# Mixing stage of an audio tower: experts in row and column halves of the array, two output matmuls, a shifted scan

### Which function is being tuned?

```python
h = _L0_tok_ref(x, ...)                       # three scan layers, pairs of positions averaged between them
# S5, on u = layernorm(h)
Lambda_bar = jnp.exp(Lambda * Delta)
B_bar = ((Lambda_bar - 1.0) / Lambda)[:, None] * B_tilde
Bu = jnp.einsum('ph,blh->blp', B_bar, u.astype(B_bar.dtype))
_, xs = jax.lax.associative_scan(_binop, (Lam, Bu), axis=1)
ys = 2.0 * jnp.einsum('hp,blp->blh', C_tilde, xs).real
h = h + ys + D * u
# experts (E = 32, hidden 16), on xf = layernorm(h)
idx = jnp.argmax(xf @ router_w.T + router_b, axis=-1)
hid = relu(jnp.einsum('nd,ndh->nh', xf, W1[idx]) + b1[idx])
h = h + relu(jnp.einsum('nh,nhd->nd', hid, W2[idx]) + b2[idx])
```

### What was edited?

- An expert tile holds 8 experts of one batch instead of 4 of both, so there are 4 tiles instead of 8. `up` becomes a pair of matmuls, one for each batch, in the row halves of the array (64 rows each), into two banks; `down` a pair in its column halves (64 columns each), into the two halves of one bank. The mask matmul is a pair as well, on 32 rows each. Each batch has its own hidden bank, so the next `up` waits for both rectifies of the one before.
- The S5 output is two matmuls instead of four: GpSimd first adds the turned products into `re` and `nim`, and the factor 2 sits in the tables.
- The scans and the turning back of a chunk move to the start of the next step, and `finish` a step later.
- The tables are made on VectorE and ScalarE in group 0's preparation, before the first layer's scans. The contraction of the very last quarter of the layers (three fills) runs inside step 0 of the mixing stage, into three banks.

The diff, cut to its core:

```diff
@@ -38,7 +38,7 @@
 TOK = 124
 NTOK = W0 // TOK
 E_FFN, H_FFN = 32, 16
-EXP_PER_TILE = P // (2 * H_FFN)
+EXP_PER_TILE = P // H_FFN
 TILES = E_FFN // EXP_PER_TILE
 COLD = -1e30
 TWO_PI = 6.283185307179586
...
@@ -551,20 +558,20 @@
                 mm(dst, mean_w, sq).then_inc(s["var"], 1)
 
             def drive(c):
-
                 pe.wait_ge(A["u"], c + 1)
+                mm(bank_v, b_re, uA)
+                mm(bank_x, b_im, uA).then_inc(A["bu"], 1)
+
+            def open_y(c):
+
                 if not known_below(c, 1):
                     pe.wait_ge(A["h"], c)
-                mm(bank_v, b_re, uA)
-                mm(bank_x, b_im, uA).then_inc(A["bu"], 1)
                 mm(bank_y, s5_diag, uA, stop=False).then_inc(A["du"], 1)
 
             def output(c):
-                pe.wait_ge(A["qpool"], 2 * c + 2)
-                pe.wait_ge(A["qdve"], 2 * c + 2)
-                for i, (wt, at) in enumerate(((c_re2, 0), (c_im2n, 1), (c_re2n, 3), (c_im2n, 2))):
-                    last = mm(bank_y, wt, q[at], start=False, stop=(i == 3))
-                last.then_inc(A["y"], 1)
+                pe.wait_ge(A["turned"], 2 * c + 2)
+                mm(bank_y, c_re, re, start=False, stop=False)
+                mm(bank_y, c_im, nim, start=False).then_inc(A["y"], 1)
 
             def route(half, c):
                 pe.wait_ge(B["u"], c + 1)
@@ -579,69 +586,82 @@
                 pe.wait_ge(B["pick"], 5 * c + 5)
                 for j in range(NTOK):
                     last = nc.tensor.transpose(bank_vb[:, TOK * j:TOK * (j + 1)],
-                                               cold_rows[0:TOK, 2 * E_FFN * j:2 * E_FFN * j + P], eye[0:TOK, 0:TOK])
+                                               cold_rows[0:TOK, P * j:P * (j + 1)], eye[0:TOK, 0:TOK])
                 last.then_inc(B["coldT"], 1)
 
             def up(half, c, k):
-                if k >= 2 or not known_below(c, 1):
-                    pe.wait_ge(B["relu"], TILES * c + k - 1)
-                mm(bank_h[k % 2], w1[:, P * k:P * (k + 1)], uB[half], stop=False)
+
+                if k or not known_below(c, 1):
+                    pe.wait_ge(B["relu"], 2 * (TILES * c + k))
+                for b in range(2):
+                    at = slice(D * b, D * (b + 1))
+                    nc.tensor.matmul(bank_h[b], w1[at, P * k:P * (k + 1)], uB[half][at, :],
+                                     start=True, stop=False, tile_position=(D * b, 0))
                 if k == 0:
                     pe.wait_ge(B["copied"], 2 * c + 2)
-                mm(bank_h[k % 2], expand[:, k, :], coldT, start=False).then_inc(B["hid"], 1)
+                for b in range(2):
+                    at = slice(D * b, D * b + E_FFN)
+                    last = nc.tensor.matmul(bank_h[b], expand[at, k, :], coldT[at, :],
+                                            start=False, stop=True, tile_position=(D * b, 0))
+                last.then_inc(B["hid"], 1)
+
+            def open_o(c):
+                pe.wait_ge(B["copied"], 2 * c + 2)
+                if not known_below(c, 1):
+                    pe.wait_ge(B["fin"], c)
+                mm(bank_o, b2, hot, stop=False)
 
             def down(c, k):
-                if k == 0:
-                    if not known_below(c, 1):
-                        pe.wait_ge(B["fin"], c)
-                    mm(bank_o, b2, hot, stop=False)
-                pe.wait_ge(B["relu"], TILES * c + k + 1)
-                mm(bank_o, w2[:, P * k:P * (k + 1)], hid[k % 2], start=False, stop=(k == TILES - 1)).then_inc(B["down"], 1)
+
+                pe.wait_ge(B["relu"], 2 * (TILES * c + k + 1))
+                for b in range(2):
+                    last = nc.tensor.matmul(bank_o[D * b:D * (b + 1), :], w2[:, D * k:D * (k + 1)], hid[k % 2][b],
+                                            start=False, stop=(k == TILES - 1), tile_position=(0, D * b))
+                last.then_inc(B["down"], 1)
 
             def step(half, i):
                 a, y, b, e = [stage(i, lag) for lag in range(4)]
+                other = 1 - half
                 if a is not None:
                     center(A, a, bank_x)
                 if b is not None:
                     center(B, b, bank_xb[:, 0:W0])
                 if e is not None:
-                    up(1 - half, e, 0)
-                    up(1 - half, e, 1)
+                    up(other, e, 0)
+                if known_below(i, 1):
+                    last_fill(0)
                 if a is not None:
                     variance(A, a, bank_v, sqA)
                 if b is not None:
                     variance(B, b, bank_vb[:, 0:W0], sqB)
+                if known_below(i, 1):
+                    last_fill(1)
+                    last_fill(2)
                 if e is not None:
+                    open_o(e)
                     down(e, 0)
-                    up(1 - half, e, 2)
-                    down(e, 1)
-                    up(1 - half, e, 3)
+                    up(other, e, 1)
                 if y is not None:
                     output(y)
-                if e is not None:
-                    down(e, 2)
-                    up(1 - half, e, 4)
                 if a is not None:
                     drive(a)
-                if e is not None:
-                    down(e, 3)
-                    up(1 - half, e, 5)
                 if b is not None:
                     route(half, b)
                 if e is not None:
-                    down(e, 4)
-                    up(1 - half, e, 6)
-                    down(e, 5)
-                    up(1 - half, e, 7)
-                    down(e, 6)
+                    up(other, e, 2)
+                if a is not None:
+                    open_y(a)
+                if e is not None:
+                    down(e, 1)
+                    up(other, e, 3)
+                    down(e, 2)
                 if b is not None:
                     turn(b)
                 if e is not None:
-                    down(e, 7)
+                    down(e, 3)
 
             pe.wait_ge(m_load, 16 * N_WEIGHTS)
             pe.wait_ge(m_set, 3)
...
@@ -827,14 +855,15 @@
 
             def copy_cold(c):
                 act.wait_ge(B["coldT"], c + 1)
-                nc.scalar.copy(coldT, bank_vb[0:2 * E_FFN, 0:W0]).then_inc(B["copied"], 1)
-                nc.scalar.activation(hot, bank_vb[0:2 * E_FFN, 0:W0], ACT.Identity, scale=-1.0, bias=1.0).then_inc(B["copied"], 1)
+                nc.scalar.copy(coldT, bank_vb[:, 0:W0]).then_inc(B["copied"], 1)
+                nc.scalar.activation(hot, bank_vb[:, 0:W0], ACT.Identity, scale=-1.0, bias=1.0).then_inc(B["copied"], 1)
 
             def rectify(c, k):
                 act.wait_ge(B["hid"], TILES * c + k + 1)
                 if k >= 2 or not known_below(c, 1):
                     act.wait_ge(B["down"], TILES * c + k - 1)
-                nc.scalar.activation(hid[k % 2], bank_h[k % 2], ACT.Relu, bias=b1[:, k:k + 1]).then_inc(B["relu"], 1)
+                for b in range(2):
+                    nc.scalar.activation(hid[k % 2][b], bank_h[b], ACT.Relu, bias=b1[:, k:k + 1]).then_inc(B["relu"], 1)
 
             def step(half, i):
                 a, _, b, e = [stage(i, lag) for lag in range(4)]
@@ -846,29 +875,18 @@
                     square(B, b, bank_xb[:, 0:W0], sqB)
                 if e is not None:
                     rectify(e, 0)
-                    rectify(e, 1)
                 if a is not None:
                     inverse_std(A, a, bank_v, lnA, rsA)
                 if b is not None:
                     inverse_std(B, b, bank_vb[:, 0:W0], lnB, rsB)
+                if known_below(i, 1):
+                    for j in range(FILLS):
+                        read_z(LAST, 1, TILES_G - 1, j, last_fills[j][:, :])
                 if e is not None:
-                    for k in range(2, TILES):
+                    for k in range(1, TILES):
                         rectify(e, k)
 
-            act.wait_ge(m_small, 16 * N_SMALL)
-            nc.scalar.activation(col[:, 0:1], s5c[:, 2:3], ACT.Exp).then_inc(m_acol, 1)
-            act.wait_ge(m_tab, 1)
-            nc.scalar.activation(col[:, 3:4], col[:, 1:2], ACT.Exp).then_inc(m_acol, 1)
...
+            then(ts(tt0, NSIN, cc(15), None, ALU.mult))
+            then(stt(T1R, COS, cc(14), tt0, ALU.mult, ALU.subtract))
+            then(ts(tt1, NSIN, cc(14), None, ALU.mult))
+            then(stt(T1I, COS, cc(15), tt1, ALU.mult, ALU.add))
+
+            then(nc.vector.memset(DEC, 0.0))
+            ts(DEC.rearrange("p (s t) -> p s t", s=SEQS)[:, :, 1:], COS.unsqueeze(1).broadcast_to([P, SEQS, T3])[:, :, 1:],
+               0.0, cc(3), ALU.mult, ALU.add).then_inc(m_tables, 1)
+
+            layer_bodies(dve, body)
+
+            dve.wait_ge(s_scan, PAIRS * gbase[LAYERS])
+            nc.vector.memset(ones_row, 1.0).then_inc(m_set, 1)
+            nc.vector.memset(eps, 1e-5).then_inc(m_set, 1)
...
             def turn_back(c):
                 dve.wait_ge(A["z"], 2 * c + 2)
```

(130 more changed lines are left out.)

42 lines of the change are left out of this document (11 added, 31 removed).

### Where does the old version spend its time?

How to read it: one execution, slowest core, us unless ns; L and a number is a source line. 1 busy time by engine, 2 the same in 40 slices (tenths; PEclk the granted TensorE clock), 3 DMA queues, 4 the chain that set the end, 5 groups by cost and what they waited for, 6 DMA issues and landing times.

```text
span 6373.7 us, 115806 instructions
## 1 busy us (share of the span) xinstructions
PE 5068.4 (80%) x35437; PEld 2072.7 (33%) x35437; DVE 5961.3 (94%) x4016; ACT 4973.1 (78%) x10250; POOL 5855.3 (92%) x964
## 2 busy tenths in 40 slices
PE   6777777878787878787877777777777777777799
PEld 2333333333333333333333333333333333333354
DVE  7999999999999999999999999999999999999733
ACT  6888888888888888888888888888888888888433
POOL 7999999999999999999999999999999999999411
PEclk8899999898989898989899999999989999999899
DMA  7888778888888888888888888888888888887300
GB/s 239 262 262 261 261 261 262 259 264 259 262 260 262 260 264 259 262 260 263 259 263 263 264 262 258 261 263 261 262 259 263 262 265 263 265 263 265 120 8 10
DMA packets 561477, 1561.79 MB, mean 245 GB/s; under 512 B 172113, under 2 KB 320338, under 8 KB 561170
## 3 DMA queue, kind: packets, MB, share of 16 engines
q1 hardware_dynamic: 561298, 1559.93, 76.0%
HBM read 1469.00 MB, written 90.59 MB: 245 GB/s over the span
## 4 chain that ended last, share of the span: by engine, by line
DVE 44%; issue 24%; PE 16%; POOL 10%; ACT 2%; DMA 2%; DVEq 1%; SPq 0%; ACTq 0%; POOLq 0%
DVE hT L905 43%; POOL u L1102 10%; PE z_bank L412 4%; PE decay L394 4%; PE decay L533 3%; ACT decay L686 2%; PE prep_bank L533 2%; DMA u<-dx_rows 1%; PE z_bank L422 1%; PE z_bank L533 1%; PE prep_bank L493 1%; DVEq L904 1%; PE prep_bank L438 1%; DVE dx L916 1%; ACT z_sb L695 0%
## 5 line engine op out<-in xcount | busy, mean ns | idle before, releaser
L1102 POOL TENSOR_TENSOR u<-u,Bt 128x2976 f32<-128x2976 f32 x896 | 5786.8, 6493 | 166.3 <-DMA u<-dx_rows 164.2
L905 DVE TENSOR_TENSOR_SCAN hT<-decay,u 128x744 f32<-128x744 f32 x3584 | 5770.1, 1684 | 134.5 <-ACT decay L686 111.0
L686 ACT ACTIVATE decay<-decay,a_neg 128x371 f32<-128x371 f32 (+2 forms) x7168 | 3633.5, 555 | 627.6 <-PE decay L394 600.1
L394 PE MATMUL decay<-stk,spread 96*128 96x371 bf16 (+2 forms) x7168 | 1911.9, 355 | 1258.0 <-DVE hT L905 1159.6
L412 PE MATMUL z_bank<-hT,Cst 128*32 128x256 f32 x21504 | 1620.2, 424 | 6.6 <-DVE hT L905 4.3
L394 PEld LDWEIGHTS decay<-stk,spread 96*128 96x128 bf16 x7168 | 448.9, 100 | 2814.0 <-DVE hT L905 2606.6
L695 ACT COPY z_sb<-z_bank 128x512 f32<-128x512 f32 x1344 | 805.9, 600 | 384.9 <-PE z_bank L412 384.0
L412 PEld LDWEIGHTS z_bank<-hT,Cst 128*32 128x32 f32 x21504 | 598.2, 117 | 787.0 <-issue 533.2
L422 PE MATMUL z_bank<-stk,spread 96*128 96x372 bf16 x1341 | 330.1, 361 | 0.0
L493 PEld LDWEIGHTS prep_bank<-tmap,yT 64*128 64x128 f32 x1344 | 207.0, 219 | 134.4 <-issue 134.4
L493 PE MATMUL prep_bank<-tmap,yT 64*128 64x32 f32 (+3 forms) x1344 | 246.6, 308 | 0.0
(11 more groups left out here) (132 smaller groups left out, 2519.2 us busy)
## 6 DMA issues: line engine op xcount, KB each, us to landing
u<-dx_rows SPq DMA_DIRECT2D x3584, 372.0 KB, 4.1
delta_parts<-parts SPq DMA_DIRECT2D x112, 279.0 KB, 6.9
stk<-delta_parts SPq DMA_DIRECT2D x112, 279.0 KB, 5.1
y_rows<-z_sb SPq DMA_DIRECT2D x1792, 12.0 KB
yT<-y_rows SPq DMA_DIRECT2D x112, 192.0 KB, 4.7
dx_rows<-dx SPq DMA_DIRECT2D x112, 186.0 KB, 2.7
xT<-in_x SPq DMA_DIRECT2D x64, 186.0 KB, 4.3
xP<-in_x SPq DMA_DIRECT2D x64, 186.0 KB, 3.9
```

Of the source, the lines that this page charges most:

```text
L394: nc.tensor.matmul(slot[:, e, :, 1:], spread[0:PARTS * QR, TILES_G * q + er // TILES_G, :], src[:, er % TILES_G, :, 1:], start=True, stop= ...
L686: last = nc.scalar.activation(bank, bank, ACT.Exp, scale=a_neg[:, l, c:c + 1])
L905: nc.vector.tensor_tensor_scan(hT[q % 2][:, i * PAIR:(i + 1) * PAIR], pair_slot(p), u[c % RING][:, part * PAIR:(part + 1) * PAIR], 0.0, AL ...
L1102: tt(here, here, Bt[buf][:, :].unsqueeze(1).broadcast_to([P, 2 * HALVES * CHUNK, W0]), ALU.mult).then_inc(s_u, 1)
```

### How long did it take before?

| what | before |
|---|---|
| time, median of 3 runs | 6378.29 us (6377.5 to 6378.56) |
| the profiled execution's own time | 6375.66 us |
| its span | 6373.7 us |
| TensorE (PE) busy | 5068.4 us, 80% |
| VectorE (DVE) busy | 5961.3 us, 94% |
| ScalarE (ACT) busy | 4973.1 us, 78% |
| GpSimd (POOL) busy | 5855.3 us, 92% |
| last scan of the three layers ends | 5966.74 us |
| steps of the mixing stage, 6050 to 6250 us | PE 50.0 busy in each 50 us, DVE 16.9 to 19.2, ACT 17.4 to 18.8, POOL 8.4 to 10.7 |

### What did the forecast say?

The prediction took TensorE to bound the mixing stage behind nearly untouched scan layers. Savings of 98 (full steps), 15 (draining) and 8 (first drive), less 5, made 116 us: likeliest 6262 us, range 6240 to 6295.

### What happened to the run time?

The kernel now needs 1.0% less time.

The change made the kernel faster by 1%: 6312.69 us (median of 4 runs, 6305.18 to 6320.06) against 6378.43 beside it (6377.5 to 6382.07), a ratio of 0.9895 (95% interval 0.9883 to 0.9907). That is 66 us less, where 116 were forecast, and outside the forecast range of 6240 to 6295. The profiled execution took 6317.07 us, with a span of 6315.2; the difference of the two profiled spans is 58.5 us.

What follows compares the result with a forecast made beforehand.

Steps and rivals of the forecast that it cites:

- TensorE bounds a step, and the halves overlap: Mixing stage: TensorE is busy throughout, and two row or column halves run at once, cutting a step from 23.04 us.
- A step of 15.5 us: Mixing stage, one chunk: 14.9 us of TensorE work plus 0.6 for rectifies, instead of 23.04.
- four down pairs priced like one full matmul each: Mixing step, expert tiles: four down slots with overlapping column halves, 2.4 us together.
- ten other full matmuls: Mixing step, TensorE: ten full matmuls besides up and down, at 0.61 us each, 6.1 together.
- The term for the rectifies: Mixing step: up waits for two rectifies of 0.57 us; only the last two lack cover, so 0.6 added.
- the chain through GpSimd: Mixing step: GpSimd's turning, drive, products and pick form a loop of some 13 us, close to the step but shorter.
- The stage as a whole: Mixing stage: 98 us saved by full steps, 15 by draining ones, 8 in front, about 4 lost to lag and longer start chain.
- three draining ones: Mixing stage: three draining steps save about 5 us each, 15 together.
- the first drive: Front of the mixing stage: without the 10 us table chain, the first drive comes some 8 us earlier.
- The chain fits there, late by 1 at most: Group 0: the table chain fits into VectorE's 17.67 us idle before its first scan, delaying it by 1 us at most.
- The layers were taken to be untouched: Three scan layers, filling the span up to 5966.80 us: the change hardly touches them.
- The rival, halves that do not overlap (6391 us): Mixing stage: no overlap gives step 21, stalls by rectifies and GpSimd's chain add 3, making 24 us; slower kernel given 0.02.

### Why the prediction had the direction right and the size wrong

The main cause of the measured gain is the mixing stage, which is bound by TensorE: experts in halves of the array, in half as many tiles, and two output matmuls instead of four cut a step from 23.04 to 16.27 us and the stage from 407.0 to 295.7, by 111. What kept the kernel from gaining that much is the tables' move to the start. It cost 26.9 us before the first scan and 25.8 us inside the scan layers. With the tables put back in front of the mixing stage, and everything else of the change kept, the kernel took 6270.43 us, 103 less than the kernel before measured beside it (the change: 66 less).

- **TensorE bounds a step, and the halves overlap: right.** With the up matmuls over all 128 rows instead of halves, a step took 18.41 us instead of 16.27, the mixing stage 33.5 us more, and the kernel 6349.26 us. Only the row halves of `up` were taken back by themselves; what the column halves of `down` and the two output matmuls gave is read from the rows alone. The row halves agree with the Trainium skill, TensorE: Matmul & The Clock Gate, section "Part 3: Packing small matmuls — row/col tiling", by which matmuls in tiles of different rows or columns run at the same time; here the two halves' records start at most 0.01 us apart.
- **A step of 15.5 us: 16.27 measured.** The forecast added four up pairs with masks (4.3 us), four down pairs priced like one full matmul each (2.4), ten other full matmuls (6.1), routing and transposes (2), and 0.6 for rectifies on ScalarE that TensorE would have to wait for. In the measured step these are 4.4, 3.1, 7.0, 1.8 and 0. The up pairs were priced right (1.08 each, measured 1.09). Two terms were too small: a down pair takes 0.78 instead of 0.61, and the ten others take 0.70 on average (0.82 right behind a pair of masks) instead of 0.61. The term for the rectifies was not needed, nor did the chain through GpSimd stall the step: TensorE was busy for 50 of 50 us. The 0.8 us that remain are 10 us over thirteen steps.
- **The stage as a whole: 98 + 15 + 8 - 4 = 117 forecast, 111 measured.** 98 us were to come from thirteen full steps, 15 from three draining ones, 8 from the first drive, and 4 were to be lost on an added lag. The full steps gave 88 (6.77 each). The first drive came 5.6 us sooner behind the last scan instead of 8, because the first chunk now waits for the load of h: TensorE idled 11.04 us in front of it. What is left, 18 us for the draining steps and the lag together instead of 11, made up part of this.
- **"The chain fits there, late by 1 at most": the step that failed first.** The forecast took 10 us for the table chain from the place where it stood, with GpSimd idle beside it, and laid it into VectorE's 17.67 us of idle time before its first scan. But the row with that idle time names GpSimd as what ended it: GpSimd multiplies there, and four of VectorE's small operations took 6.34 to 6.43 us instead of 0.21 to 0.26. When GpSimd was made to wait for the tables, they took 0.21 to 0.26, the chain 9.6, and the first scan moved from 67.37 to 46.69. So the first scan was late by 26.9 us instead of 1. The Trainium skill states this in SBUF — State Buffer, section "SBUF: two separate sides": VectorE and GpSimd share a pair of ports which one of them holds for a whole instruction; it concerns VectorE operations in a 2-port mode, or with two inputs in SBUF beside a GpSimd operation that reads SBUF. The trace agrees; the layers' scans, with one input in SBUF and one in PSUM, run at 1.68 us beside the same multiplies.
- **The layers were taken to be untouched: the second step that failed.** The forecast had no term for them ("this change hardly touches them"), and they grew by 25.8 us, 22.9 of it in the second layer. That the second layer's part comes from the code ahead of ScalarE's loops, and not from the late start or the tables themselves, was shown both ways. With the tables late, a block of idle work in ScalarE's program alone (four one-column operations and two table loads, ended before the first scan) lengthened the second layer from 1691.5 to 1723.3 us, and the gain over the kernel before fell from 103 to 80 us. With the tables early, 32 one-column copies more shortened it from 1718.0 to 1691.1. That makes the place of the loop in ScalarE's program the likeliest cause. The loss stands at the head of the loop's body: ScalarE waits about 2 us for nothing that the profile shows. What it waits for stays open; that it is the fetch of the next instructions was not seen in a trace. It would fit the Trainium skill, Runtime: NRT & Kernel Launch, section "Instruction fetch mechanics", which says that a taken branch to a place outside the fetched window stalls the engine. With the 32 copies the first and third layer were 15 and 10 us longer in the profiled execution; why is not known.
- **The rival, halves that do not overlap (6391 us), did not come.** Nor did the stall by rectifies and GpSimd's chain that it added: GpSimd was busy for 20 of 50 us, and TensorE for all of them.

The range missed because both lost terms lay outside the stage that was priced. In the profiled executions, the 111 us of the stage less 27 and 26 are the 59 us that were measured; the median of all executions gives 66, as the profiled one of the changed kernel was among the longer.

### What carries over to other kernels?

Before work is moved into an engine's idle time, look at what the engine beside it does there: small VectorE operations on SBUF alone, of 93 elements to a partition, each lasted as long as the GpSimd multiply beside them. Look also at what bounds the place that the work leaves: here the load of h did, and taking the tables away gained 5.7 us there against 53 lost elsewhere. A handful of instructions ahead of a long loop can cost more inside the loop than where they stand; compare the loop's length, and idle time put down to "issue" at the head of its body, and try the same code with a few idle instructions more. Halves of the array paid almost in full for up matmuls of 64 rows (a pair with its masks took 1.09 us, one full matmul with its mask 0.98 to 1.08), and less for down matmuls of 64 columns (a pair took 0.78, one full matmul 0.62 to 0.73).

### What was not expected of the hardware?

- Six small operations and loads in ScalarE's program, executed once, changed the second layer by 31.8 us (1691.5 to 1723.3), with 1.51 to 2.67 us of idle time in every other group.
- The second layer was long in all three kernels with early tables and without the copies (1718.0, 1715.1 and 1715.3 us), though their first scans stood at 67.37, 46.69 and 63.87.
- Two column halves' matmuls (four f32 records) took 0.78 us, where two row halves' took 0.82 with a switch to the bf16 mask behind them, and one full matmul 0.62. A full matmul took 0.82 right behind a pair of masks, and 0.73 behind a single mask before the change.
